# Score matmuls of two heads in the two row halves of TensorE, with q and k laid out by transfers through a DRAM scratch

## The chip, the cores and the metric

The kernel runs on one core of one Trainium2 chip. The metric is device time in microseconds (us) for one execution of the whole program; the profile is one execution on that core. Engines: PE is TensorE (PEld its weight loads), DVE VectorE, ACT ScalarE, POOL GpSimd, SP SyncE, which here issues all DMA transfers.

## The reference

Two attention layers on 16 batches of 512 queries and 120 keys, 512 features, all fp32:

```python
# layer 0: 8 heads of 16, then a feed-forward network; Q = x, K = V = ctx
Qh = (x @ W_q).reshape(b, lq, 8, 16); Kh = (ctx @ W_k)...; Vh = (ctx @ W_v)...
attn = softmax(einsum('bqhd,bkhd->bhqk', Qh, Kh) / 4)
X = x + einsum('bhqk,bkhd->bqhd', attn, Vh).reshape(b, lq, 128) @ W_o
X = relu(X @ w1.T + b1) @ w2.T + b2 + X
# layer 1: one head, unscaled, the context itself as keys and values
out = X + softmax(einsum('brd,bfd->brf', X, ctx)) @ ctx
```

## The kernel before

Everything is held transposed, features on partitions. Matmuls that need fp32 accuracy run as three passes over a high and a low fp32r part (`three_passes`, L683 to L685). The work is a pipeline of steps: step (pair, p) does the late part of batch b (feed-forward network and layer 1) and the early part of batch a = b + 1 (layer 0's attention), and at its end the projections of batch a + 1. `run_steps` lists 17 steps, on every engine in the same order; the order within a step is written out by hand at the end of each engine's `step`. Engines meet at semaphores only, and each runs its own list in order.

On PE a step is: up projection chunk 0, four rank matmul pairs, up chunk 1, four more rank pairs, up 2, transposes of the maxima, up 3, scores 0 to 3, down projection chunk 0, scores 4 to 7, down 1, the weighing of values of even and odd heads (`evens`, `odds`), down 2 and 3, late scores, the output projection, the projections of k, q and v for the next batch, the late transposes, and the output of layer 1.

The scores of layer 0 are made twice. `rank` (L743) computes them with queries on partitions, so that DVE can take the maximum over keys (L522). The negated maxima are transposed on PE (L752), copied by ACT into extra rows of `q_stack` (`stack_maxima`, L394), and `score` (L762) then computes keys x queries with the maximum subtracted, so that ACT's exponential (L399) can follow at once. The operands are stacked: `q_stack` holds for a pair of heads 32 high rows, 32 low rows, 32 high rows again, and 8 rows of maxima; `k_stack` holds high, high and low rows of k, with the rows of the other head of the pair set to zero. So one score matmul contracts over 104 rows. The stacks are built without transfers: ACT rounds k and q by pairs (L343, L360, L362), DVE subtracts (L482, L484, L490), POOL multiplies k by a mask (`build_k`, L302).

`late_exps` (L406) on ACT, `late_maxima` and `late_normalise` on DVE, `late_transpose` (L850) on PE and the late split on DVE are layer 1's softmax. `project_out` writes `early[c]`, from which DVE makes x1.

Of the kernel before, what the change touches and what calls it, by code (L numbers as in the profile page):

```python
# [7 lines left out]
PART = 128  # L8
# [9 lines left out]

STACK = 3 * PAIR_ROWS
STACK_MAX = STACK + HEADS

HEAD_ORDER = [0, 2, 4, 6, 1, 3, 5, 7]
# [9 lines left out]
def cross_attention_ffn_attention(nc, xT_d, ctx_d, ctxT_d, wq_d, wk_d, wv_d, wo_d, w1T_d, b1_d, w2T_d, b2_d,  # L34
# [15 lines left out]
    with ExitStack() as ctx:  # L50
# [14 lines left out]
        wk = sb("wk", [PART, CHUNKS, PROJ])  # L65
        wv = sb("wv", [PART, CHUNKS, PROJ])
        wq = sb("wq", [PART, CHUNKS, PROJ])
        wo = sb("wo", [PROJ, DIM])
# [8 lines left out]
        max_rows = sb("max_rows", [PART, HEADS])  # L77
# [10 lines left out]

        k_parts = sb("k_parts", [STACK, PAIRS, KEYS], fp32r)
        k_stack = sb("k_stack", [PART, HEADS, KEYS], fp32r)  # L90
        v_ones = sb("v_ones", [KEYS, HEADS, PAIR_ROWS])
        q_stack = sb("q_stack", [PART, PAIRS, QUERIES], fp32r)
        neg_max = sb("neg_max", [PART, TILES, STACK_MAX])
# [18 lines left out]
        late_norm = sb("late_norm", [PART, TILES, KEYS])  # L112
# [3 lines left out]
        w1T, w2T = x2T, outT  # L116

# [27 lines left out]
        max_rows_set = sem("max_rows_set")  # L145
        neg_max_cleared = sem("neg_max_cleared")
# [14 lines left out]
        k_built = sem("k_built")  # L161
# [3 lines left out]
        q_stacked = sem("q_stacked")  # L165
# [3 lines left out]
        max_stacked = sem("max_stacked")  # L169
# [50 lines left out]
        def _(sp):  # L220
# [11 lines left out]

            sp.dma_start(wk[:, :, :], wk_d).then_inc(kv_weights_loaded, 16)
# [6 lines left out]
            sp.dma_start(max_rows[:, :], max_rows_d).then_inc(masks_loaded, 16)  # L240
# [7 lines left out]
            load_early_keysT(1)  # L248
            load_late_keysT(0)
            sp.dma_start(w2T[:, :, :], w2T_d).then_inc(ffn_loaded, 16)  # L250
            load_keys(0, 0)
            load_keys(1, 1)

            def step(pair, p, loads=True, last=False):
                b = 2 * pair + p
                if loads:
# [32 lines left out]
        def _(pool):  # L289

            nc.gpsimd.memset(v_ones[:, :, :], 1.0).then_inc(ones_set, 1)
            pool.wait_ge(masks_loaded, 32)
            nc.gpsimd.tensor_copy(k_stack[:, :, :], max_rows[:, :].unsqueeze(2).to_broadcast([PART, HEADS, KEYS])).then_inc(max_rows_set, 1)
            pool.wait_ge(max_rows_set, 1)

            def build_k(n):

                pool.wait_ge(k_split, n + 1)
                stack = k_stack[0:STACK, :, :].rearrange("r (pair odd) k -> r pair odd k", odd=2)
                for odd in range(2):  # L300
                    rows = pair_rows[0:STACK, odd:odd + 1].unsqueeze(2).to_broadcast([STACK, PAIRS, KEYS])
                    nc.gpsimd.tensor_tensor(stack[:, :, odd, :], k_parts[:, :, :].bitcast(fp32), rows, MULT).then_inc(k_built, 1)  # L302
                    pool.wait_ge(k_built, 2 * n + odd + 1)

            build_k(0)
# [7 lines left out]
            def step(pair, p, has_late=True, has_early=True, first=False, has_next=True):  # L313
# [19 lines left out]
                if has_early and has_next:  # L333
                    build_k(a + 1)
# [4 lines left out]
        def _(act):  # L339
            def round_k(n):  # L340
                act.wait_ge(k_mm, n + 1)
                for pair_ in range(PAIRS):
                    last = nc.scalar.copy(k_parts[0:PAIR_ROWS, pair_, :], evens[PAIR_ROWS * pair_:PAIR_ROWS * (pair_ + 1), 0:KEYS])  # L343
                last.then_inc(k_rounded, 1)
# [10 lines left out]
            def stack_q(n):  # L355

                act.wait_ge(q_mm, n + 1)
                for half in range(2):
# [17 lines left out]
            def step(pair, p, has_late=True, has_early=True, first=False, has_next=True):  # L376
# [70 lines left out]
                if has_late:  # L447
                    late_exps()
# [532 lines left out]
```

## Time and profile before

| | |
|---|---|
| median of 3 runs | 727.69 us (727.28 to 731.56) |
| span of the profiled execution | 729.7 us |
| PE busy | 697.9 us, 96% |
| DVE busy | 545.0 us, 75% |
| ACT busy | 368.9 us, 51% |
| POOL busy | 213.3 us, 29% |
| DMA | 48.83 MB, mean 67 GB/s |

The span goes from the first to the last instruction of the profiled execution, the only time of its own that the profile gives. Busy times of engines overlap, and a matmul's record is longer than its share of PE, since matmuls are pipelined: what one costs is read from start to start.

### The profile page before, as it was taken

The page shows a single profiled execution, that of the slowest core. Times are in us where ns is not written, and L with a number is a line of the kernel's source. Part 1 is how long each engine was busy: PE and PEld are TensorE (multiplying, and loading weights), DVE is VectorE, ACT ScalarE, POOL GpSimd, SP SyncE. Part 2 cuts the span into 40 slices and gives each one's busy share as a digit, 9 for nine tenths or more (in the row PEclk, how much of TensorE's full clock was granted, in tenths as well). Part 3 has the DMA queues.
Part 4 walks back from the last instruction along what each step waited for, and adds up shares of the span by engine and source line. Part 5 has one row for each costly group of instructions (what it writes and reads, how often), then busy time and mean ns, then how long its engine had stood idle before and what let it go on. Part 6 is the DMA issues. An engine that isn't in the chain of part 4 may idle for free.

```text
span 729.7 us, 10819 instructions
## 1 busy us (share of the span) xinstructions
PE 697.9 (96%) x3708; PEld 565.2 (77%) x3708; DVE 545.0 (75%) x833; ACT 368.9 (51%) x759; POOL 213.3 (29%) x135
## 2 busy tenths in 40 slices
PE   4569999999999999999999999999999999999996
PEld 4347787878878787887878788787878878787786
DVE  4986887767788777778877777887777788774823
ACT  4436365654636565463656546365654636565321
POOL 1631333332133333213333331333323133330200
PEclk9579999999999999999999999999999999999998
DMA  8110040310404021040402203040220404020011
GB/s 309 50 31 42 14 143 1 89 69 14 142 13 142 0 88 67 13 142 13 142 0 90 66 13 142 10 145 0 85 71 13 142 8 148 1 84 2 28 45 57
DMA packets 20835, 48.83 MB, mean 67 GB/s; under 512 B 2768, under 2 KB 8016, under 8 KB 18640
## 3 DMA queue, kind: packets, MB, share of 16 engines
q1 hardware_dynamic: 20816, 48.58, 19.9%
q8 instruction: 11, 0.18, 0.1%
q14 instruction: 8, 0.07, 0.0%
HBM read 31.79 MB, written 16.78 MB: 67 GB/s over the span
## 4 chain that ended last, share of the span: by engine, by line
PE 92%; DVE 4%; issue 1%; ACT 1%; DMA 1%; POOL 0%; SPq 0%; DVEq 0%; POOLq 0%
PE late L683 17%; PE late L684 17%; PE late L685 17%; PE late L840 8%; PE early L762 4%; PE early L743 4%; PE early L683 3%; PE early L685 3%; PE early L684 3%; PE odds L683 2%; PE odds L685 2%; PE odds L684 2%; PE evens L770 2%; PE odds L770 2%; PE evens L705 2%; PE early L712 2%
## 5 line engine op out<-in xcount | busy, mean ns | idle before, releaser
L331 POOL TENSOR_TENSOR x1T_lo<-x1T,x1T_hi 128x512 fp32r<-128x512 f32 x64 | 82.8, 1324 | 203.9 <-ACT x1T_hi L427 203.9
L310 POOL TENSOR_TENSOR xT_lo<-xT,xT_hi 128x2048 fp32r<-128x2048 f32 x15 | 69.2, 4612 | 233.3 <-DVE xT_hi L504 233.3
L683 PE MATMUL late<-x1T_hi,w1T_hi 128*128 128x512 f32 x256 | 103.3, 404 | 0.4 <-POOL x1T_lo L331 0.3
L684 PE MATMUL late<-x1T_lo,w1T_hi 128*128 128x512 f32 x256 | 101.6, 397 | 0.0
L685 PE MATMUL late<-x1T_hi,w1T_lo 128*128 128x512 f32 x256 | 101.3, 396 | 0.0
L526 DVE TENSOR_TENSOR hT_lo<-hT,hT_hi 128x512 fp32r<-128x512 f32 x64 | 44.0, 687 | 75.0 <-ACT hT_hi L388 75.0
L683 PE MATMUL late<-hT_hi,w2T_hi 128*128 128x512 f32 (+1 forms) x248 | 98.7, 398 | 0.0
L685 PE MATMUL late<-hT_hi,w2T_lo 128*128 128x512 f32 (+1 forms) x248 | 97.2, 392 | 0.0
L684 PE MATMUL late<-hT_lo,w2T_hi 128*128 128x512 f32 (+1 forms) x248 | 96.9, 391 | 0.0
L387 ACT ACTIVATE hT<-late,b 128x512 f32<-128x512 f32 x64 | 44.0, 688 | 95.7 <-PE late L685 95.3
L522 DVE TENSOR_REDUCE neg_max<-early 128x4 f32<-128x480 f32 x128 | 75.1, 650 | 2.7 <-PE early L743 2.2
L399 ACT ACTIVATE probs<-early 120x512 f32<-120x512 f32 x128 | 66.0, 611 | 11.0 <-PE early L762 10.9
L423 ACT CAST attnT_hi<-attnT 128x256 fp32r<-128x256 f32 x32 | 13.0, 405 | 108.3 <-DVE attnT L580 108.3
L683 PEld LDWEIGHTS late<-hT_hi,w2T_hi 128*128 128x128 f32 x248 | 46.7, 188 | 22.7 <-DVE x2T L532 11.7
L840 PEld LDWEIGHTS late<-late_keysT,x2T 128*128 128x128 f32 x496 | 59.9, 191 | 2.6
L840 PE MATMUL late<-late_keysT,x2T 128*128 128x120 f32 x496 | 60.0, 274 | 0.0
L685 PEld LDWEIGHTS late<-x1T_hi,w1T_lo 128*128 128x128 f32 x256 | 48.6, 190 | 11.5
L683 PEld LDWEIGHTS late<-x1T_hi,w1T_hi 128*128 128x128 f32 x256 | 48.5, 189 | 10.6 <-POOL x1T_lo L331 1.3
L532 DVE SCALAR_TENSOR_TENSOR x2T<-late,b,x1T 128x512 f32<-128x512 f32 (+1 forms) x62 | 44.5, 717 | 15.6 <-PE late L685 15.6
L684 PEld LDWEIGHTS late<-x1T_lo,w1T_hi 128*128 128x128 f32 x256 | 48.8, 191 | 9.3
L569 DVE RECIPROCAL swapped_sum<-swapped_sum 128x256 f32<-128x256 f32 x32 | 55.8, 1744 | 0.0
L685 PEld LDWEIGHTS late<-hT_hi,w2T_lo 128*128 128x128 f32 x248 | 46.6, 188 | 10.6
(135 smaller groups left out, 1399.9 us busy)
## 6 DMA issues: line engine op xcount, KB each, us to landing
outT_dram<-outT SPq DMA_DIRECT2D x64, 256.0 KB, 2.2
xT<-xT_dram SPq DMA_DIRECT2D x15, 1024.0 KB, 6.5
early_keysT<-ctxT_dram SPq DMA_DIRECT2D x16, 240.0 KB, 3.1
late_keysT<-ctxT_dram SPq DMA_DIRECT2D x16, 240.0 KB, 2.5
keys<-ctx_dram SPq DMA_DIRECT2D x16, 240.0 KB, 3.5
xT<-xT_dram SPq DMA_DIRECT2D x4, 256.0 KB, 6.5
x2T<-w1T_dram SPq DMA_DIRECT2D x1, 1024.0 KB, 8.5
outT<-w2T_dram SPq DMA_DIRECT2D x1, 1024.0 KB, 11.6
```

The source lines that it names most:

```text
L310: nc.gpsimd.tensor_tensor(xT_lo[:, :, :], xT[p][:, :, :], xT_hi[:, :, :].bitcast(fp32), SUB).then_inc(x_split, 1)
L331: nc.gpsimd.tensor_tensor(x1T_lo[:, c, :], x1T[:, c, :], x1T_hi[:, c, :].bitcast(fp32), SUB).then_inc(x1_split, 1)
L387: nc.scalar.activation(hT[:, c % 2, :], late[c % 2][:, :], ACT.Relu, bias=b1[:, c:c + 1])
L399: nc.scalar.activation(probs[:, HEAD_ORDER[i], :], early[i % 4][0:KEYS, :], ACT.Exp, scale=SCALE).then_inc(exp_done, 1)
L522: nc.vector.reduce_max(neg_max[:, t, at:at + HALF], scores, AX.X, negate=True).then_inc(max_done, 1)
L526: nc.vector.tensor_tensor(hT_lo[:, c, :], hT[:, c % 2, :], hT_hi[:, c, :].bitcast(fp32), SUB).then_inc(h_split, 1)
L532: nc.vector.scalar_tensor_tensor(x2T[:, c, queries], bank[:, 0:width], b2[:, c:c + 1], x1T[:, c, queries], ADD, ADD).then_inc(x2_done, 1)
L569: nc.vector.reciprocal(swapped_sum[:, HALVES[half]], swapped_sum[:, HALVES[half]]).then_inc(inv_swapped, 1)
L683: nc.tensor.matmul(out, w_hi, m_hi, start=first and n == 0, stop=False)
L684: nc.tensor.matmul(out, w_hi, m_lo, start=False, stop=False)
L685: result = nc.tensor.matmul(out, w_lo, m_hi, start=False, stop=last and n == len(pairs) - 1)
L840: last = nc.tensor.matmul(bank[:, n * KEYS:(n + 1) * KEYS], x2T[:, c, t * PART:(t + 1) * PART], late_keysT[:, c, :], start=c == 0 and n == ...
```

## The change

- The heads are grouped by slot: slot s holds head s in rows 0 to 47 and head s + 4 in rows 64 to 111 (high, low, high rows of q, 16 each), with one row of maxima behind each. A score matmul contracts over 49 rows, one in each half of the array's rows, and two are issued in succession into two banks. `k_rank` holds the two heads of a slot block by block, with zeros elsewhere, for the rank matmuls; `k_score` holds them without zeros.
- ACT rounds k and q once over all 128 rows and DVE subtracts once. SP stores these into a DRAM scratch, three copies each, and loads the stacks from there, two transfers for each stack. The columns of W_q and W_k are permuted so that rows of the scratch are contiguous.
- The transposed maxima are copied once by ACT, to `neg_maxT`, and two transfers carry them into rows 48 and 112 of `q_stack`.
- POOL's mask products and most of ACT's copies are gone. The order at the end of a step changes on PE, ACT and DVE, and SP's list gets the new waits and transfers.

```diff
+            def stack_k(n, first_batch=False):
+                sp.wait_ge(k_rounded, n + 1)
+                sp.dma_start(k_scratch[0], k_hi[:, :].bitcast(fp32)).then_inc(k_stored, 16)
...
+                    sp.wait_ge(score_mm, HEADS * n)
+                sp.dma_start(k_scratch[1], k_hi[:, :].bitcast(fp32)).then_inc(k_stored, 16)
+                sp.wait_ge(k_split, n + 1)
+                sp.dma_start(k_scratch[2], k_lo[:, :].bitcast(fp32)).then_inc(k_stored, 16)
+            def stack_q(n):
+                sp.wait_ge(q_rounded, n + 1)
+                for part in (0, 2):
+                    sp.dma_start(q_scratch[part], q_hi[:, :].bitcast(fp32)).then_inc(q_stored, 16)
+                sp.wait_ge(q_split, n + 1)
+                sp.dma_start(q_scratch[1], q_lo[:, :].bitcast(fp32)).then_inc(q_stored, 16)
+            def load_stacks(n):
+                k_rows = k_scratch.rearrange("part (r h) k -> (part r) h k", h=HEADS)
+                q_rows = q_scratch.rearrange("part (r h) q -> (part r) h q", h=HEADS)
+                sp.wait_ge(k_stored, 48 * (n + 1))
+                for i in range(2):
+                    sp.dma_start(k_rank[SECOND * i:SECOND * i + STACK, :, i, :].bitcast(fp32),
+                                 k_rows[:, SLOTS * i:SLOTS * (i + 1), :]).then_inc(k_rank_loaded, 16)
+                sp.wait_ge(q_stored, 48 * (n + 1))
+                for i in range(2):
+                    sp.dma_start(q_stack[SECOND * i:SECOND * i + STACK, :, :].bitcast(fp32),
+                                 q_rows[:, SLOTS * i:SLOTS * (i + 1), :]).then_inc(q_stack_loaded, 16)
+                for i in range(2):
+                    sp.dma_start(k_score[SECOND * i:SECOND * i + STACK, :, :].bitcast(fp32),
+                                 k_rows[:, SLOTS * i:SLOTS * (i + 1), :]).then_inc(k_score_loaded, 16)
+            def load_max(n):
+                sp.wait_ge(maxT_copied, n + 1)
+                for i in range(2):
+                    row = SECOND * i + STACK
+                    sp.dma_start(q_stack[row:row + 1, :, :].bitcast(fp32),
+                                 neg_maxT[SLOTS * i:SLOTS * (i + 1), :].bitcast(fp32)).then_inc(max_loaded, 16)
...
             load_early_keysT(1)
+            stack_k(0, first_batch=True)
+            stack_q(0)
+            load_stacks(0)
             load_late_keysT(0)
             sp.dma_start(w2T[:, :, :], w2T_d).then_inc(ffn_loaded, 16)
+            load_max(0)
             load_keys(0, 0)
             load_keys(1, 1)
+            stack_k(1)
+            stack_q(1)
+            load_stacks(1)
...
+                    load_max(a)
                     sp.wait_ge(late_score_mm, b + 1)
                     load_late_keysT(b + 1)
+                    if loads:
+                        stack_k(a + 1)
+                        stack_q(a + 1)
+                        load_stacks(a + 1)
                     for c in range(CHUNKS):
                         sp.wait_ge(out_done, CHUNKS * b + c + 1)
...
-            def stack_q(n):
+            def round_q(n, first_batch=False):
                 act.wait_ge(q_mm, n + 1)
...
+                nc.scalar.copy(q_hi[:, :], odds[:, :]).then_inc(q_rounded, 1)
...
                     act.wait_ge(maxT_mm, a + 1)
-                    for half in range(2):
-                        nc.scalar.copy(q_stack[STACK:STACK_MAX, 2 * half:2 * half + 2, :],
-                                       evens[STACK:STACK_MAX, :].unsqueeze(1).to_broadcast([HEADS, 2, QUERIES])).then_inc(max_stacked, 1)
+                    if has_late:
+                        act.wait_ge(max_loaded, 32 * a)
+                    nc.scalar.copy(neg_maxT[:, :], evens[0:HEADS, :]).then_inc(maxT_copied, 1)
...
                 if has_late:
                     late_exps()
+                if has_next:
+                    round_k(a + 1)
                 round_x1(0)
                 round_x1(1)
                 if has_late:
                     round_late_probsT()
+                if has_next:
+                    round_q(a + 1)
                 round_x1(2)
                 round_x1(3)
                 if has_next:
-                    round_k(a + 1)
                     copy_v(a + 1)
-                    stack_q(a + 1)
...
                 if has_late:
                     late_maxima()
+                if has_next:
+                    split_k(a + 1)
                 x1(0)
                 x1(1)
...
                     split_late_probsT()
                 if has_next:
-                    split_k(a + 1)
+                    split_q(a + 1)
                 if has_late:
                     for c in range(CHUNKS):
                         out(c)
-                if has_next:
-                    split_q(a + 1)
...
                     if i == 0:
-                        pe.wait_ge(k_built, 2 * a + 2)
                         pe.wait_ge(v_copied, a + 1)
-                    if t == 0:
-                        pe.wait_ge(q_stacked, 2 * a + half + 1)
-                        pe.wait_ge(q_split, PAIRS * a + 2 * half + 2)
+                        pe.wait_ge(k_rank_loaded, 32 * (a + 1))
+                        pe.wait_ge(q_stack_loaded, 32 * (a + 1))
...
+                    slot, rows = h % SLOTS, slice(SECOND * (h // SLOTS), SECOND * (h // SLOTS) + STACK + 1)
+                    if i == 0:
+                        pe.wait_ge(k_score_loaded, 32 * (a + 1))
+                        pe.wait_ge(max_loaded, 32 * (a + 1))
+                    if i >= 4:
+                        pe.wait_ge(exp_done, HEADS * a + (i // 2 * 2) - 2)
+                    nc.tensor.matmul(early[i % 4][0:KEYS, :], k_score[rows, slot, :], q_stack[rows, slot, :],
                                      start=True, stop=True).then_inc(score_mm, 1)
...
-                q_first, q_rest = (range(1), range(1, CHUNKS)) if has_late else (range(CHUNKS), [])
+                if has_next and has_late:
+                    project_q(a + 1, range(1))
+                if has_late:
+                    late_scores(range(3, CHUNKS))
                 if has_next:
-                    project_q(a + 1, q_first)
-                if has_late:
-                    late_scores(range(3, CHUNKS))
+                    project_k(a + 1)
                 for c in range(CHUNKS):
                     project_out(c)
                 if has_next:
-                    project_k(a + 1)
+                    project_q(a + 1, range(1, 3) if has_late else range(CHUNKS))
                 if has_late:
                     late_transpose()
+                if has_next and has_late:
+                    project_q(a + 1, range(3, CHUNKS))
                 if has_next:
-                    project_q(a + 1, q_rest)
                     project_v(a + 1)
```

## Rows read from the trace of the kernel before

**Rows 1.** The chain that ended last, its shares by engine:
```profile
PE 92%; DVE 4%; issue 1%; ACT 1%; DMA 1%; POOL 0%; SPq 0%; DVEq 0%; POOLq 0%
```
**Rows 2.** Timeline, the end of a step; columns: start us, length us, engine, line:
```profile
301.69 0.48 PE L683 MATMUL early<-attnT_hi,wo_hi 128*128 128x512 f32 x1
...
303.93 0.21 ACT L406 ACTIVATION_READ_ACCUMULATOR late_probs<-late,late_neg_max 128x1 f32 x1
...
304.56 1.05 PE L705 MATMUL evens<-early_keysT,wk 128*128 128x120 f32 x8
...
305.45 0.60 PE L850 MATMUL late<-ident,late_norm 128*120 128x128 f32 x4
...
307.98 1.04 PE L712 MATMUL early<-wv,early_keysT 128*120 128x128 f32 x8
...
314.45 1.06 PE L743 MATMUL early<-k_stack,q_stack 96*128 96x240 f32 x8
```
**Rows 3.** Timeline of the next step, ACT, then PE:
```profile
323.30 1.92 ACT L394 CAST q_stack<-evens 8x1024 fp32r<-8x1024 f32 x2
...
325.04 1.09 PE L762 MATMUL early<-q_stack,k_stack 104*120 104x512 f32 x4
...
344.29 0.48 PE L683 MATMUL early<-attnT_hi,wo_hi 128*128 128x512 f32 x1
```
**Rows 4.** Timeline of the same step, second group of scores and weighing of values:
```profile
328.76 1.08 PE L762 MATMUL early<-q_stack,k_stack 104*120 104x512 f32 x4
...
329.68 0.39 PE L683 MATMUL late<-hT_hi,w2T_hi 128*128 128x512 f32 x1
...
332.24 0.40 PE L685 MATMUL late<-hT_hi,w2T_lo 128*128 128x512 f32 x1
...
332.57 1.07 PE L770 MATMUL evens<-probs,v_ones 120*32 120x512 f32 x8
...
333.45 1.04 PE L770 MATMUL odds<-probs,v_ones 120*32 120x512 f32 x8
...
334.42 0.50 PE L683 MATMUL late<-hT_hi,w2T_hi 128*128 128x512 f32 x1
...
334.76 0.39 PE L684 MATMUL late<-hT_lo,w2T_hi 128*128 128x512 f32 x1
```
**Rows 5.** Groups by line of ACT, then DVE: busy us, mean ns, idle before:
```profile
L360 ACT CAST q_stack<-odds 32x512 fp32r<-32x512 f32 x64 | 37.1, 579 | 3.4 <-PE odds L685 2.2
...
L343 ACT CAST k_parts<-evens 32x120 fp32r<-32x120 f32 x64 | 16.0, 250 | 0.6
...
L490 DVE TENSOR_TENSOR q_stack<-odds,q_stack 32x512 fp32r<-32x512 f32 x64 | 43.9, 686 | 4.0 <-ACT q_stack L360 2.0
```
**Rows 6.** The output stores of 256 KB from 300 to 316 us:
```profile
L269 SPq DMA_DIRECT2D outT_dram<-outT x4: 332/344/356, 311.1 to 312.9; - x4
...
DMA to landing us min/median/max: 2.1/2.3/2.9
```
**Rows 7.** DMA issues from 50 to 54 us: KB each, us to landing:
```profile
xT<-xT_dram SPq DMA_DIRECT2D x1, 1024.0 KB, 4.8
early_keysT<-ctxT_dram SPq DMA_DIRECT2D x1, 240.0 KB, 2.5
```
**Rows 8.** Stretches: busy times, then granted clock, DMA share, GB/s:
```profile
17.00:18.00 1.00, 0.50 (x2) 0.53 (x3) 0.15 (x1) 0.95 (x3) 0.00 (x0) 0.58 1.04 432
...
47.10:49.00 1.90, 1.88 (x8) 1.57 (x9) 0.88 (x2) 0.16 (x1) 0.00 (x0) 1.00 0.00 0
...
58.20:61.50 3.30, 3.30 (x9) 2.58 (x9) 2.52 (x5) 0.35 (x1) 0.00 (x0) 0.50 0.00 0
```
**Rows 9.** Timeline of PE at the start, idle time before and its releaser bracketed:
```profile
17.50 2.03 PE L743 MATMUL early<-k_stack,q_stack 96*128 96x240 f32 x8 [2.57 <-ACT q_stack L362]
...
47.12 0.50 PE L683 MATMUL early<-attnT_hi,wo_hi 128*128 128x512 f32 x1 [1.44 <-DVE attnT_lo L584]
...
57.12 1.21 PE L743 MATMUL early<-k_stack,q_stack 96*128 96x240 f32 x8 [1.48 <-POOL k_stack L302]
```

More of the change, by code:

```diff
@@ L291, in _ @@
             nc.gpsimd.memset(v_ones[:, :, :], 1.0).then_inc(ones_set, 1)
[L292 to L305, printed above, removed]
+            nc.gpsimd.memset(k_rank[:, :, :, :].bitcast(fp32), 0.0).then_inc(stacks_set, 1)
+            nc.gpsimd.memset(q_stack[:, :, :].bitcast(fp32), 0.0).then_inc(stacks_set, 1)
+            nc.gpsimd.memset(k_score[:, :, :].bitcast(fp32), 1.0).then_inc(stacks_set, 1)
             def split_x(n, p):
@@ L339, in _, with round_k @@
         def _(act):
-            def round_k(n):
+            def round_k(n, first_batch=False):
                 act.wait_ge(k_mm, n + 1)
-                for pair_ in range(PAIRS):
-                    last = nc.scalar.copy(k_parts[0:PAIR_ROWS, pair_, :], evens[PAIR_ROWS * pair_:PAIR_ROWS * (pair_ + 1), 0:KEYS])
-                last.then_inc(k_rounded, 1)
+                if not first_batch:
+                    act.wait_ge(k_stored, 48 * n)
+                nc.scalar.copy(k_hi[:, :], evens[:, 0:KEYS]).then_inc(k_rounded, 1)
             def copy_v(n, first_batch=False):
@@ L353, in copy_v @@
                 nc.scalar.copy(pairs[:, :, 1, HEAD_DIM:2 * HEAD_DIM], halves[:, :, 1, :]).then_inc(v_copied, 1)
-            def stack_q(n):
+            def round_q(n, first_batch=False):
                 act.wait_ge(q_mm, n + 1)
-                for half in range(2):
-                    for pair_ in range(2 * half, 2 * half + 2):
-                        nc.scalar.copy(q_stack[0:PAIR_ROWS, pair_, :], odds[PAIR_ROWS * pair_:PAIR_ROWS * (pair_ + 1), :]).then_inc(q_rounded, 1)
-                    act.wait_ge(q_rounded, PAIRS * n + 2 * half + 2)
-                    nc.scalar.copy(q_stack[2 * PAIR_ROWS:STACK, 2 * half:2 * half + 2, :],
-                                   q_stack[0:PAIR_ROWS, 2 * half:2 * half + 2, :].bitcast(fp32)).then_inc(q_stacked, 1)
+                if not first_batch:
+                    act.wait_ge(q_stored, 48 * n)
+                nc.scalar.copy(q_hi[:, :], odds[:, :]).then_inc(q_rounded, 1)
             act.wait_ge(wq_loaded, 16)
-            nc.scalar.copy(wq_hi[:, :, :], wq[:, :, :]).then_inc(wq_split, 1)
+            nc.scalar.copy(wq_hi[:, :, :].rearrange("p c (r h) -> p c r h", h=HEADS),
+                           wq[:, :, :].rearrange("p c (h r) -> p c r h", h=HEADS)).then_inc(wq_split, 1)
             for c in range(CHUNKS):
@@ L519, in maxima @@
                     dve.wait_ge(rank_mm, HEADS * a + i + 1)
[L520 to L522 removed]
+                    scores = early[i % 4][:, 0:HALF * KEYS].rearrange("q (s i k) -> q s i k", i=2, k=KEYS)
+                    by_slot = neg_max[:, t, :].rearrange("q (i s) -> q s i", i=2)
+                    nc.vector.reduce_max(by_slot[:, 2 * half:2 * half + 2, :], scores, AX.X, negate=True).then_inc(max_done, 1)
                 def split_h(c):
@@ L704, in project_k @@
                 for c in range(CHUNKS):
-                    last = nc.tensor.matmul(evens[:, 0:KEYS], wk[:, c, :], early_keysT[:, c, :], start=c == 0, stop=c == CHUNKS - 1)
+                    last = nc.tensor.matmul(evens[:, 0:KEYS], wk_by_row[:, c, :], early_keysT[:, c, :], start=c == 0, stop=c == CHUNKS - 1)
                 last.then_inc(k_mm, 1)
@@ L741, in rank @@
                     for n in range(2):
-                        pair_ = 2 * half + n
-                        last = nc.tensor.matmul(early[i % 4][:, 2 * KEYS * n:2 * KEYS * (n + 1)], q_stack[0:STACK, pair_, t * PART:(t + 1) * PART],
-                                                k_stack[0:STACK, 2 * pair_:2 * pair_ + 2, :], start=True, stop=True)
+                        slot = 2 * half + n
+                        last = nc.tensor.matmul(early[i % 4][:, 2 * KEYS * n:2 * KEYS * (n + 1)], q_stack[0:STACK_ROWS, slot, t * PART:(t + 1) * PART],
+                                                k_rank[:, slot, :, :], start=True, stop=True)
                     last.then_inc(rank_mm, 1)
```

110 lines of the change are left out of this document (56 added, 54 removed).

## The prediction

> **What bounds the kernel now.** I read the chain that ended last first: TensorE (PE) holds 92% of it, DVE 4%, ACT and DMA 1% each [rows 1]. So a steady step is a queue of matmuls without holes, and only two things move the end: fewer PE microseconds, or a hole in PE. A step is one batch late and the next one early; the first output projection of two steps starts at 301.69 and 344.29, so a step takes 42.6 us [rows 2, 3]. Next I read the PE rows around the scores and at the end of the step, because each hole opened there is paid in each step. Last I read the transfers, the clock rows and the start. Below, clock readings of one step (301.69 to 314.45, and 323.30 to 325.04) are used as a frame for the step after the change. The sum is made against the profiled span, 729.7 us, which lies 2.0 above the median of the runs, 727.69; I take these 2.0 off at the end. The runs before spread by 0.6%, so about 1% is what can be told from no change.
>
> **Scores in pairs.** Four scores now take 328.76 to 329.68, 0.92 us, 0.23 each [rows 4]. Eight scores in four concurrent pairs would take half, a gain of 0.46 per group of four. The trace has no row halves, but it has column quarters, in the weighing of values: eight records of the even heads start at 332.57 and the odd ones 0.88 later. Entering them costs 332.57 - 332.24 - 0.23 = 0.10; leaving costs 334.42 - 333.45 - 0.88 = 0.09, and then 0.34 instead of 0.23 to the next matmul, 0.11 [rows 4]. So 0.30 per group, twice a step. Bounds of the gain per group: 0.46 (no such cost) to -0.30 (costs, and no concurrency); I take 0.2, as part of the entry hides in a wait below: 0.4 per step. The rank matmuls keep their count and their 240 columns: nothing. The exponentials are awaited by twos; four of them run beside the 12 matmuls of a quarter of the down projection, which still cover them: nothing.
> The Trainium skill bears on both sides of this. "TensorE: Matmul & The Clock Gate" (Part 3) says that matmuls in different row groups run at once, some 4 ns apart; by that alone the gain is 0.9 per step. "TensorEngine Tiling" (Key Properties) says that a change of tiling mode drains the engine, which speaks against the change, and by both it is 0.3. The rows of the column quarters agree with both.
>
> **The maxima by transfer.** Now ACT copies the transposed maxima in two passes from 323.30, and the first score starts at 325.04, right behind the last up projection [rows 3]. After: one copy of 512 columns (0.58, [rows 5]) ends at 323.9; SP wakes and issues two transfers, each occupying it 0.34 [rows 6], the second at about 324.4. They carry 8 KB each, and no row is that small. Nearest: 240 KB lands 2.5 after issue and 1024 KB 4.8 [rows 7], so 2.9 ns per KB and 1.8 fixed; a 256 KB store lands in 2.1 to 2.9 [rows 6]. Landing between 1.4 (2.1 less 256 KB of moving) and 2.5; I take 1.7. The score starts at 326.1 instead of 325.04: a PE hole of 1.1 (0.7 to 1.9). Queued behind it on PE are the down projection and all that follows; ACT's exponentials and DVE wait in turn. It comes in 15 steps.
>
> **q and k through DRAM.** Before, the first rank matmul follows the projections at 314.45 without waiting. The end of the step is re-sorted by the change: k projection (0.89), output projection (2.87), two q chunks (six matmuls, 1.39) stand ahead of the late transposes [rows 2, 4], so PE comes to these at 301.69 + 5.15 = 306.84. On DVE the new k split stands ahead of x1 and waits for ACT's rounding of k, which stands behind the late exponentials, over at 304.14 [rows 2]. 304.14 + 0.25 (k rounded, [rows 5]) + as much for the split + two x1 passes of 0.69 (as long as L490, [rows 5]) + normalisation 0.9 (one such pass and a short reciprocal, an estimate) = about 306.95: PE waits 0.2. Then the transposes (0.35), the last q chunk (0.79 with its entry), done at 308.35. The v projection, as long as k's, ends at 309.0; the late split on DVE only at 309.2, as only four passes of PE cover it now: 0.2 more. Together 0.4 per step (0.1 to 0.6). From the v projection to the first rank PE has 6.47 of work [rows 2], so rank is due at 314.9.
> The q chain: ACT rounds q (0.6) to 309.05, DVE splits it behind the late split (0.7) to 309.8, SP has the first two stores out and issues the third at 310.0. Third of a stream of 256 KB stores: 2.1 to 2.9 [rows 6], I take 2.5. SP waits for all three, then issues two loads of 384 KB at 312.6. By the line through 240 and 1024 KB, 768 KB land 4.05 after the first issue (2.9 if each half has the engines to itself, 6 if the k loads ahead and the stores behind slow them). That is 316.7, with PE's wake 316.8: a hole of 1.9 (0.8 to 3.7), in 14 steps. Behind it on PE stands the whole step; ACT's ReLUs follow PE in order. On SP the output stores, keys, and the next x now stand behind the wait for q; they start some 3 us later, x (4.8 to land, [rows 7]) at about 318, while its rounding on DVE comes only after the last up projection at 325.04 [rows 3]: covered by over 2 us, so it costs nothing; without that cover PE would wait for the low part of x late in the step.
> The Trainium skill, "DMA: Bandwidth & Descriptors" (Rules for kernel authors), says that two transfers to disjoint partition halves serialise, since both use all 16 engines. By that 4.05 holds; without it the hole would be 0.75 and the total 16 us less. No row of before shows a pair of halves.
>
> **The clock.** A PE hole can cost twice. After 2.57 idle before 17.50 the granted clock fell (0.58 in the next stretch). After 1.48 idle before 57.12 it stood at 0.50, 1.2 GHz, from 58.2 to 61.5. After 1.44 idle before 47.12 it held at 1.00, 2.4 GHz [rows 8, 9]. In 3.3 us at half clock PE does 1.65 of full-speed work, so a fall costs 1.6. The rank hole of 1.9 lies between 1.48 and 2.57, which both fell, but 1.44 did not: three in four steps, 1.2 per step (0 to 3.2, if both holes bring one each).
>
> **What is removed.** The ACT copies, DVE splits of quarters and the POOL products that built q_stack and k_stack stood off the chain, which gives ACT and DVE 5% in all, most of it at the start [rows 1]. Worth 0 per step. Narrower transposes: between 0 and 0.2, taken as 0.
>
> **The start.** The first rank waited until 17.50, with q projected at 14.93 [rows 9]. After: rounded, split, stored, loaded (0.7 + 0.7 + 0.4 + 2.5 + 4.05 = 8.4) it comes at about 23: +5.5. In the same step the q projection, which filled the wait for the attention output before 47.12, now stands behind the output projection: 47.12 + 5.5 + 2.9 + 2.8 + 8.4 = 66.7 for the next rank, instead of 57.12 [rows 9]: +9.6 in all, and a fall of the clock: 11 (6 to 16).
>
> **Sum.** Per step 1.9 + 0.4 + 1.2 + 1.1 - 0.4 = 4.2; times 14 = 58.8. The last early step has no q chain: 0.7. With the start 70.5. 729.7 + 70.5 - 2.0 = **798 us**.
>
> **Rivals.**
> *The clock holds.* A hole of under 2 us is not far from the 1.44 that cost nothing. Then 14 x 1.2 less: 781. Chance 0.2.
> *Loads beside other traffic are slower.* k loads of 480-byte runs, late output stores and scratch stores share the queue; rank's hole 3.7, and two falls in most steps: 2.6 more per step, 834. For it: a store in a stream lands up to 2.9. Against: reads are first in line. Chance 0.2.
> *No concurrency.* The pairs run one after the other and pay the drains: 1.0 more in 15 steps, 813. Chance 0.1. Against it stand the column quarters.
> *Not slower.* The fixed part of a landing is small. The point from which it decides is 0.7 us: then the maxima land before the score is due, the third store lands 2.15 after issue (768 KB in a stream from 309.2) and the loads 2.95, so rank's hole is 0.5, and with the 0.4 ahead of it is paid back by pairs at their full 0.9. The start alone is left, 9.6 less 1.5 on each of its two chains: 734. Against it: the line through the two loads gives 1.8 fixed. Chance 0.05.
> The forecast has 0.45, with its own range 782 to 816.
>
> **Range and chances.** Bounds taken together reach from 743 to 886; such agreement of all terms is unlikely. 762 to 835 leaves out the "not slower" case, the longest loads, and the cheap end of the clock case: under 2 in 10. Faster than 720: 0.02 (that rival, with the start hidden too). Within 1%: 0.03. Slower: 0.95.
>
> **What would show it.** In the profile after: rank matmuls with idle time ahead released by the q load, 1.9 mean; scores with idle released by the maxima's transfer, 1.1; PE busy below 92% of the span; slices of the granted clock below 9 all along; pairs of scores starting together. Wrong would be: q loads landing under 3 us after issue, a clock that stays full, or a wait for x_lo that I hold to be covered.

## The result, and the profile after

| | before | after |
|---|---|---|
| median (runs) | 728.24 us (4; 727.28 to 731.56) | 873.19 us (4; 871.70 to 874.94) |
| span of the profiled execution | 729.7 us | 871.7 us |
| PE busy | 697.9 us, 96% | 735.6 us, 84% |
| DMA | 48.83 MB | 83.11 MB |

The ratio is 1.197, 95% interval 1.195 to 1.200: slower, as forecast, but by 145 us where 70 were forecast. 873 lies outside the range of 762 to 835.

The chain that ended last, its shares by engine; it answers to [rows 1]:

```profile
PE 66%; DMA 21%; SPq 3%; DVE 3%; ACT 3%; issue 3%; ACTq 0%; DVEq 0%
```

DMA had 1% of the chain and now has 21%. PE has fallen from 92% to 66%: it is no longer a queue without holes. The rest of this section finds the holes in one steady step. Timeline of PE (start, length, engine, line, and in brackets the idle time before it with its releaser; a row at the edge of a view counts only the matmuls inside it); it answers to [rows 2 to 4]:

```profile
383.42 0.96 PE L795 MATMUL early<-k_rank,q_stack 112*128 112x240 f32 x3 [5.08 <-DMA q_stack<-q_scratch]
...
393.09 0.60 PE L804 MATMUL evens<-ident,neg_max 128*8 128x128 f32 x4
...
397.67 0.73 PE L816 MATMUL early<-q_stack,k_score 49*120 49x512 f32 x4 [1.18 <-DMA q_stack<-neg_maxT]
398.33 0.50 PE L737 MATMUL late<-hT_hi,w2T_hi 128*128 128x512 f32 x1
398.67 0.39 PE L738 MATMUL late<-hT_lo,w2T_hi 128*128 128x512 f32 x1
...
401.00 0.39 PE L739 MATMUL late<-hT_hi,w2T_lo 128*128 128x512 f32 x1
401.32 0.72 PE L816 MATMUL early<-q_stack,k_score 49*120 49x512 f32 x4
...
416.78 1.06 PE L759 MATMUL evens<-early_keysT,wk_by_row 128*128 128x120 f32 x8
...
421.86 0.60 PE L904 MATMUL late<-ident,late_probs 128*120 128x128 f32 x4
...
423.86 0.50 PE L737 MATMUL late<-late_probsT_hi,keys_hi 120*128 120x512 f32 x1
...
434.48 2.03 PE L795 MATMUL early<-k_rank,q_stack 112*128 112x240 f32 x8 [4.76 <-DMA q_stack<-q_scratch]
...
440.51 0.73 PE L795 MATMUL early<-k_rank,q_stack 112*128 112x240 f32 x5
```

Rank to rank a step takes 434.48 - 383.42 = 51.1 us instead of 42.6. In a step two rows carry a bracket: the first score waits 1.18 for the maxima, rank 4.76 for the q load. From the first row of the end of the step to the first output matmul it is 423.86 - 416.78 = 7.08, as before the change [rows 2: 307.98 + 0.79 - 301.69], so nothing is lost there.

The chain of waits from the last q projection to the rank matmul (start, length, what):

```profile
422.93 0.24 PE odds L739
...
423.19 0.59 ACT q_hi L413
...
424.64 2.92 DMA q_scratch<-q_lo
...
427.58 0.31 SPq L273
...
427.93 6.42 DMA q_stack<-q_scratch
434.35 0.14 issue
434.48 1.61 PE early L795 x6
```

The last store takes 2.92, and from the issue of the first load at 427.58 to the first rank matmul it is 6.9. Here is what the transfers do meanwhile, and what PE's clock does (busy times of PE, PEld, DVE, ACT and POOL, then granted clock, DMA share, GB/s); it answers to [rows 8]:

```profile
426.80:429.70 2.90, 2.90 (x13) 2.03 (x11) 0.85 (x2) 0.00 (x0) 0.11 (x1) 1.00 0.61 162
429.70:434.40 4.70, 0.02 (x1) 0.00 (x0) 0.00 (x0) 1.26 (x2) 0.00 (x0) 0.80 1.02 182
434.50:439.00 4.50, 4.50 (x15) 3.92 (x16) 2.95 (x5) 0.00 (x0) 0.00 (x0) 0.50 1.08 331
439.50:443.00 3.50, 3.50 (x21) 3.00 (x20) 2.06 (x4) 1.26 (x2) 0.00 (x0) 1.00 0.48 199
```

In the second row PE does nothing, the DMA engines are busy all the time (share 1.02), and yet they move 182 GB/s; in the third, with other transfers, the same share moves 331. In that third row PE works at half clock: the first to the second rank group takes 440.51 - 434.48 = 6.03 instead of 3.68 before the change (314.45 [rows 2] to 318.13).

DMA issues (KB each, median us from issue to landing, that is, until all of it has arrived), which answer to [rows 6, 7]:

```profile
outT_dram<-outT SPq DMA_DIRECT2D x64, 256.0 KB, 6.9
xT<-xT_dram SPq DMA_DIRECT2D x15, 1024.0 KB, 8.6
q_stack<-q_scratch SPq DMA_DIRECT2D x32, 384.0 KB, 5.6
q_scratch<-q_hi SPq DMA_DIRECT2D x32, 256.0 KB, 2.4
q_scratch<-q_lo SPq DMA_DIRECT2D x16, 256.0 KB, 2.9
```

What was issued behind the q loads (outputs, x) lands late too, but no matmul waits for it.

At the start, which answers to [rows 9]:

```profile
27.91 1.39 PE L795 MATMUL early<-k_rank,q_stack 112*128 112x240 f32 x5 [13.27 <-DMA q_stack<-q_scratch]
...
75.38 1.82 PE L795 MATMUL early<-k_rank,q_stack 112*128 112x240 f32 x7 [6.46 <-DMA q_stack<-q_scratch]
```

The sum over the profiled spans: the second rank starts 18.3 later (75.38 - 57.12); fourteen steps from it to the last rank take 717.2 instead of 598.3, 119 more or 8.5 each; the end behind the last rank takes 4.8 more. Together 142.0, which is 871.7 - 729.7. Of the 8.5, rank's hole is 4.9 (all 16 sum to 88.1; less the two at the start, 68.4, by 14), the clock 2.3 (6.0 instead of 3.7 from the first to the second rank group), the maxima's hole 1.35, the scores -0.24; 0.2 remain unassigned.

### The profile page after: what moved, and what is told of

The parts are those of the page before. It is cut to its first block, busy times and chain, and to the rows that moved or that the text cites. A ratio compares the mean times of both kernels' runs of the same rounds, so it can differ in the third digit from the quotient of the medians.

```text
span 871.7 us, 10773 instructions
## 1 busy us (share of the span) xinstructions
PE 735.6 (84%) x3708; PEld 574.6 (66%) x3708; DVE 475.6 (55%) x721; ACT 276.9 (32%) x615; POOL 189.1 (22%) x105
## 2 busy tenths in 40 slices
DMA packets 45524, 83.11 MB, mean 95 GB/s; under 512 B 18113, under 2 KB 24897, under 8 KB 41793
## 4 chain that ended last, share of the span: by engine, by line
PE 66%; DMA 21%; SPq 3%; DVE 3%; ACT 3%; issue 3%; ACTq 0%; DVEq 0%
PE late L737 12%; DMA q_stack<-q_scratch 12%; PE late L738 11%; PE late L739 11%; PE late L894 6%; DMA q_scratch<-q_lo 5%; PE early L795 5%; DMA q_stack<-neg_maxT 3%; PE early L816 2%; PE early L737 2%; PE early L739 2%; PE early L738 2%; PE odds L737 2%; PE odds L739 2%; PE odds L738 2%
## 5 line engine op out<-in xcount | busy, mean ns | idle before, releaser
L386 POOL TENSOR_TENSOR x1T_lo<-x1T,x1T_hi 128x512 fp32r<-128x512 f32 x64 | 88.2, 1400 | 246.0 <-ACT x1T_hi L478 246.0
L795 PE MATMUL early<-k_rank,q_stack 112*128 112x240 f32 x256 | 50.5, 359 | 88.1 <-DMA q_stack<-q_scratch 88.1
L737 PE MATMUL late<-x1T_hi,w1T_hi 128*128 128x512 f32 x256 | 112.6, 440 | 0.6 <-POOL x1T_lo L386 0.6
L795 PEld LDWEIGHTS early<-k_rank,q_stack 112*128 112x128 f32 x256 | 46.2, 263 | 95.9 <-issue 94.5
L738 PE MATMUL late<-x1T_lo,w1T_hi 128*128 128x512 f32 x256 | 109.1, 426 | 0.0
L739 PE MATMUL late<-x1T_hi,w1T_lo 128*128 128x512 f32 x256 | 108.1, 422 | 0.0
L737 PE MATMUL late<-hT_hi,w2T_hi 128*128 128x512 f32 (+1 forms) x248 | 101.8, 411 | 0.0
L737 PEld LDWEIGHTS late<-x1T_hi,w1T_hi 128*128 128x128 f32 x256 | 55.0, 215 | 12.9 <-POOL x1T_lo L386 1.4
L739 PEld LDWEIGHTS late<-x1T_hi,w1T_lo 128*128 128x128 f32 x256 | 53.1, 207 | 13.6
L738 PEld LDWEIGHTS late<-x1T_lo,w1T_hi 128*128 128x128 f32 x256 | 54.4, 213 | 10.9
```

The source lines that it names most:

```text
L386: nc.gpsimd.tensor_tensor(x1T_lo[:, c, :], x1T[:, c, :], x1T_hi[:, c, :].bitcast(fp32), SUB).then_inc(x1_split, 1)
L737: nc.tensor.matmul(out, w_hi, m_hi, start=first and n == 0, stop=False)
L738: nc.tensor.matmul(out, w_hi, m_lo, start=False, stop=False)
L739: result = nc.tensor.matmul(out, w_lo, m_hi, start=False, stop=last and n == len(pairs) - 1)
L795: last = nc.tensor.matmul(early[i % 4][:, 2 * KEYS * n:2 * KEYS * (n + 1)], q_stack[0:STACK_ROWS, slot, t * PART:(t + 1) * PART], k_rank[: ...
```

## The experiments

Each kernel is the changed one with an edit, unless said otherwise. The edits are shown shortened: casts, semaphore increments and parts of long lines are left out, and comments added. Two questions: what sets the time of the q load, and what each hole costs.

**e1: k loads first.** k_score is loaded before q is stored, so that q's loads are the last.

```diff
-            stack_q(a + 1)
-            load_stacks(a + 1)
+            load_k(a + 1)      # k_rank, k_score
+            stack_q(a + 1)
+            load_q(a + 1)
```

> The loads of k_rank and k_score (runs of 480 bytes) are issued ahead of the stores of q instead of around the loads of q; nothing else moves. Theory 1 (the loads of q are slow because of the company on the queue: k_score's small pieces and the output stores right behind): about 1 us of the excess is k_score's, so the two loads of q land in about 4.6 and 5.6 us instead of 5.6 and 6.6, the hole before rank shrinks from 4.9 to about 3.9, and the time falls by about 14 to 860. Theory 2 (the loads of q are slow by themselves: 96 rows of 8 KB, read from a scratch just written): landing stays within 0.3 us, the time stays within 5 us of 873.

Measured: 877.10 us (875.57 to 878.29), ratio 1.201 [1.198, 1.205]; the q loads land in 5.6 as before the edit. The company of k_score is not the cause.

**e2: q alone.** As e1, and the first output store waits until rank has run, so that nothing is issued behind the q loads.

```diff
-                        sp.wait_ge(out_done, CHUNKS * b + c + 1)
+                        if loads and c == 0:
+                            sp.wait_ge(rank_mm, HEADS * (a + 1) + 3)
+                        else:
+                            sp.wait_ge(out_done, CHUNKS * b + c + 1)
```

> As e1_k_first, and the output stores with all that follows them on SP wait until the third rank matmul pair has been issued, so that the loads of q have the queue to themselves. Theory 1: 768 KB land in about 4.05 us as the line through the loads of before says, the hole before rank is 2.1 to 2.4, and with part of the clock the time is 810 to 835. Theory 2: the second load still lands in over 5.5 us, the hole stays over 4.3, the time over 855.

Measured: 876.23 us (874.94 to 878.38), ratio 1.200 [1.196, 1.203]. DMA issues of e2:

```profile
outT_dram<-outT SPq DMA_DIRECT2D x64, 256.0 KB, 2.2
xT<-xT_dram SPq DMA_DIRECT2D x15, 1024.0 KB, 6.6
q_stack<-q_scratch SPq DMA_DIRECT2D x32, 384.0 KB, 5.6
```

The output stores are back at 2.2, so their 6.9 was the queue behind q. The q loads keep their 5.6: they are slow by themselves, and slow down what follows, not the reverse.

**f1: runs of 2 KB.** A row of the scratch gets 16 more columns, so that no two rows of 2 KB are contiguous.

```diff
-    (3, PROJ, QUERIES), fp32, kind="Internal").ap()
+    (3, PROJ, QUERIES + 16), fp32, kind="Internal").ap()[:, :, 0:QUERIES]
```

> The rows of q's scratch get 64 bytes of padding, so that a row of q_stack is loaded from four separate runs of 2 KB instead of one of 8 KB; the same bytes in the same number of transfers. Theory R (the loads are slow because each is few long pieces, 48 rows of 8 KB on 16 engines): the second load lands in 4 to 5 us instead of 6.6, the hole before rank falls to 3.4 or less, and with part of the clock the time is 825 to 850. Rivals (the scratch was just written; or the 96 destination partitions limit): landing and time stay, 873 within 5.

Measured: 875.41 us (873.82 to 877.22), ratio 1.199 [1.195, 1.202]; landing 4.5 / 5.6 / 7.0 (min, median, max), where the changed kernel has 4.5 / 5.6 / 6.9. No effect.

**f2: old rows.** Two scratches in turn; the loads read the one stored a step before, so q_stack holds the q of another batch.

```diff
-    stack_q(a + 1)
-    load_stacks(a + 1)
+    stack_q(a + 1, p)
+    load_stacks(a + 1, 1 - p)
```

> Two scratches for q, used in turn; the loads read the one that was written a step earlier, so q_stack holds the previous batch's q from the third batch on (this part of the result is changed). Theory S (the loads are slow because they read rows that were stored just before): the second load lands in under 5 us and the time is 825 to 850. If the source's age plays no part: landing within 0.3 us of after, time 873 within 5.

Measured: 872.51 us (872.48 to 873.57), ratio 1.195 [1.192, 1.199]; landing 4.3 / 5.6 / 7.0. That the rows have just been written is not the cause.

**g1: all 128 partitions.** The same 768 KB, laid out over 128 partitions; the layout is no longer that of the heads.

```diff
-    for i in range(2):
-        sp.dma_start(q_stack[SECOND * i:SECOND * i + STACK, :, :], q_rows[:, SLOTS * i:SLOTS * (i + 1), :])
+    for s in (slice(0, 2), slice(2, 3)):
+        sp.dma_start(q_stack[:, s, :], q_scratch[s].rearrange("part row q -> row part q"))
```

> The two q loads carry the same 768 KB in rows of 2 KB, but to 128 partitions (512 KB to slots 0 and 1, 256 KB to slot 2) instead of 48 and 48; the layout is then no longer that of the heads. Theory P (a transfer to few partitions is slow): they land some 4.0 us after issue (a line through the 240 KB and 1024 KB loads of the kernel before), rank starts 2.4 us sooner in each step, 873 - 14 x 2.4 = 840 us, less if the clock then holds in some steps. Theory D (reading the scratch back is slow whatever the destination): 5.6 us, 870 to 877 us.

**g2: 96 partitions.** Two transfers of two slots each, to partitions 0 to 95.

```diff
+    q_by_half = q_scratch.rearrange("part (x h) q -> (part x) h q", h=SLOTS)
+    for s in range(0, SLOTS, 2):
+        sp.dma_start(q_stack[0:2 * STACK, s:s + 2, :], q_by_half[:, s:s + 2, :])
```

> The same 768 KB from the same scratch, in two transfers of two slots to 96 partitions each, instead of two transfers of four slots to 48 partitions; the second half of the heads then lies in rows 48 to 95, not 64 to 111. Theory P: landing between the 5.6 us of the 48 rows and the 4.0 us expected of 128 rows, 4.5, rank some 1.5 us sooner, 873 - 14 x 1.5 = 852 us. Theory D: 5.6 us, 870 to 877 us.

**g3: half the bytes.** Slots 0 and 1 alone, to the same 48 + 48 partitions.

```diff
-    sp.dma_start(q_stack[SECOND * i:SECOND * i + STACK, :, :], q_rows[:, SLOTS * i:SLOTS * (i + 1), :])
+    sp.dma_start(q_stack[SECOND * i:SECOND * i + STACK, 0:2, :], q_rows[:, SLOTS * i:SLOTS * i + 2, :])
```

> Only slots 0 and 1 of each half are loaded, 192 KB to 48 partitions twice; heads 2, 3, 6 and 7 are computed from old rows of zeros. If the time goes by bytes (2.0 us fixed, as the shortest transfers take, and 3.6 to 4.4 us for 768 KB), the loads land 3.8 to 4.2 us after issue, rank starts 1.8 to 2.2 us sooner, 873 - 14 x 2 = 845 us. If it is a time for each transfer that does not hang on its size: 5 us or more, 865 us or more.

**g4: high rows ahead.** q_hi is stored once; its four transfers to 16 partitions each go ahead of the wait for the low rows.

```diff
+    sp.wait_ge(q_stored, 16 * (n + 1))
+    for part in (0, 2):
+        for i in range(2):
+            load_q(i, part, 0)      # 16 partitions, 128 KB
+    sp.wait_ge(q_lo_stored, 16 * (n + 1))
+    for i in range(2):
+        load_q(i, 1, 1)
```

> The high rows of q are stored once and loaded from that one copy (four transfers of 128 KB to 16 partitions each), while the low rows are still being stored; only the low rows, 256 KB in two transfers to 16 partitions, are loaded behind the last store. If the time goes by bytes, the end of the loads moves forward by about as much as the first 512 KB start sooner, 2 us: 873 - 14 x 2 = 845 us. Theory P (fewer partitions are slower still): 16 partitions take longer than 48 for the same bytes, landing at 6 us or more, no gain or a loss, 870 to 900 us.

| | us | ratio [95%] | landing, min / median / max | rank waits in all |
|---|---|---|---|---|
| after | 873.19 | 1.197 [1.195, 1.200] | 4.5 / 5.6 / 6.9 | 88.1 |
| g1, 128 partitions | 826.24 | 1.132 [1.129, 1.136] | 3.5 / 3.8 / 4.3 | 49.0 |
| g2, 96 partitions | 846.11 | 1.160 [1.156, 1.163] | 3.7 / 4.6 / 5.5 | 64.7 |
| g3, half the bytes | 808.99 | 1.108 [1.101, 1.116] | 2.8 / 3.3 / 3.9 | 42.3 |
| g4, 16 partitions | 869.06 | 1.188 [1.183, 1.193] | 3.1 / 4.5 / 5.9 | 80.3 |

The waits of PE in g1 (waiter, releaser: us in total, times, longest), the load in one of its steps (start, length, what), and the waits of PE in g4:

```profile
PE early L795 <- DMA q_stack<-q_scratch: 49.0, 16, 10.6
```

```profile
355.63 0.39 SPq L273
...
356.06 3.89 DMA q_stack<-q_scratch
359.95 0.14 issue
```

```profile
PE early L802 <- DMA q_stack<-q_scratch: 80.3, 16, 13.2
```

The same bytes land the sooner the more partitions they go to: 5.6 (48 each), 4.6 (96), 3.8 (128); in one steady step the last of them lands 6.8, 5.8 and 4.3 after the first issue. It is not the number of pieces: f1 and g1 move the same 83.11 MB in the same 50131 packets. g3 shows that the rest is by bytes: 384 KB less shorten rank's hole from 4.9 to 1.9 per step ((42.3 - 11.6 - 3.6) / 14), 7.7 ns per KB where the line of the prediction had 2.9. g4, with two thirds of the bytes issued ahead of the wait for the last store, gains 0.5 per step ((80.3 - 13.2 - 6.0) / 14 = 4.4) instead of 2: from first issue to last landing its loads take 7.7 in a steady step (424.97 to 432.63). That its transfers to 16 partitions are slower still fits this, but they also run beside that store, and none lands as late as the 6 expected (5.9 at most). Theory P holds, theory D falls. g1 and g3 came out lower than the 840 and 845 expected: the start is shorter too (the second rank comes at 69.99 and 70.16 instead of 75.38), the clock costs less (below), and g3's hole fell by 2.9 where 2 were expected.

**e3: the hole filled.** 18 matmuls of the up projection's shape, whose result is dropped, stand in rank's hole; work is added, and only the clock can pay for it.

```diff
...
+    for _ in range(18):
+        nc.tensor.matmul(late[1][:, :], w1T_hi[:, 0, 0:PART], x1T_hi[:, 0, :], start=True, stop=True)
     for i in range(4):
         rank(i)
```

> 18 matmuls of 512 columns whose result nobody reads (4.2 us at full clock) are put on PE between up(0) and the first rank matmul, where PE otherwise idles 4.9 us. Theory A (the hole costs a second time through the granted clock): the clock stays at 1.00, rank and up(1) take 3.7 us instead of 6.0, 2.3 less in each of 14 steps, so about 841. Theory B (rank and up(1) are slow after the hole for another reason, such as the loads that go on beside them): no change, 873, or slower if the added matmuls outlast the hole.

Measured: 840.45 us (837.10 to 842.45), ratio 1.152 [1.148, 1.156]. Timeline of PE in e3:

```profile
412.45 4.37 PE L936 MATMUL late<-x1T_hi,w1T_hi 128*128 128x512 f32 x18
...
417.79 1.13 PE L795 MATMUL early<-k_rank,q_stack 112*128 112x240 f32 x8 [0.97 <-DMA q_stack<-q_scratch]
421.56 0.61 PE L795 MATMUL early<-k_rank,q_stack 112*128 112x240 f32 x4
```

The hole with its filling is still 417.79 - 412.45 = 5.3 long, so the loads are no sooner. But with 0.97 of it idle, the granted clock is 1.00 from 417.8 to 421.5, the first to the second rank group is 3.77 instead of 6.03, and 33 us come back over the steps: that part of the loss was the clock's.

g3 prices one fall, since its holes lie near 2 us. Timeline of PE in g3, two steps:

```profile
354.87 1.13 PE L795 MATMUL early<-k_rank,q_stack 112*128 112x240 f32 x8 [1.58 <-DMA q_stack<-q_scratch]
358.64 1.06 PE L795 MATMUL early<-k_rank,q_stack 112*128 112x240 f32 x8
...
494.81 1.34 PE L795 MATMUL early<-k_rank,q_stack 112*128 112x240 f32 x8 [1.95 <-DMA q_stack<-q_scratch]
500.14 1.06 PE L795 MATMUL early<-k_rank,q_stack 112*128 112x240 f32 x8
```

After 1.58 idle the second group follows at 3.77, after 1.95 at 5.33: a fall costs 1.56 here. Of the 14 steady steps of g3, with holes of 1.58 to 2.19, ten paid for a fall and four didn't (1.58, 1.65, 1.78, 2.03). In the changed kernel, after 4.5 to 5.2, it costs 2.1 to 2.6.

**e4: maxima ahead of the third ReLU.** ACT copies the transposed maxima before, not behind, `relu(2)`.

```diff
-    for c in range(3):
+    for c in range(2):
         relu(c)
     stack_maxima()
+    relu(2)
     relu(3)
```

> ACT copies the transposed maxima ahead of the third ReLU instead of behind it, so SP starts the transfer of the maxima about 1.0 us earlier. If the hole before the scores is the transfer's latency behind ACT's copy, it shrinks from 1.2 to about 0.2, 1.0 in 15 steps: about 858. If the scores wait for something else (the ReLU that is now later, or the down projection), the time stays within 5 of 873.

Measured: 867.32 us (866.34 to 871.93), ratio 1.190 [1.185, 1.195]. Waits of PE in e4; before the edit this row had 21.3 in 16:

```profile
PE early L817 <- DMA q_stack<-neg_maxT: 11.7, 16, 3.4
```

The hole falls by 0.6 per step, from 1.18 to 0.56, and not by the 1.0 expected: the copy can't start before PE's transposes are done, so it moves by less than the ReLU's length. That the scores wait for the transfer behind the copy is shown by this. But the time falls by 6 us and not by 15 times 0.6, for behind the same hole of 4.9 before rank the first to the second rank group now takes 6.33 on average instead of 6.02. In the step that starts at 432.90 the clock stands at 0.50 up to 438.0, for 5.1 us, where the changed kernel had 4.5. So half of a step's gain went back to the clock; why it stays low for longer is not shown.

**f3: both chains hidden.** q is projected ahead of the last quarter of the down projection and stored and loaded beside it; the transposes of the maxima stand in the middle of `up(2)`; e4's edit; k comes last.

```diff
     down(2)
+    project_q(a + 1, range(CHUNKS))
     down(3)
...
+    project_v(a + 1)
+    project_k(a + 1)
```

> The same transfers, hidden: all of q is projected right after down(2), rounded and split while DVE does the attention's division, stored and loaded ahead of the k transfers; v and k are projected behind the late transposes; the maxima are transposed inside up(2) and copied ahead of the third ReLU. Theory (the two transfers on PE's path and the clock behind them are the whole loss of a step): the holes before rank and before the scores are under 0.3, a step takes 42.5 to 43.2, and the time is 740 to 760, the start's 10 to 20 us being left. Rival (the stacks through DRAM cost a step something else, such as contention of transfers with x, keys or the output): over 780.

Measured: 767.59 us (765.78 to 768.25), ratio 1.051 [1.047, 1.054]. PE rows with idle time in one step of f3:

```profile
382.50 1.16 PE L806 MATMUL early<-k_rank,q_stack 112*128 112x240 f32 x8 [0.26 <-DMA k_rank<-k_scratch]
389.13 0.60 PE L815 MATMUL evens<-ident,neg_max 128*8 128x128 f32 x4 [0.38 <-DVE neg_max L587]
418.41 0.65 PE L917 MATMUL late<-ident,late_probs 128*120 128x128 f32 x4 [0.35 <-DVE late_probs L611]
426.65 1.16 PE L806 MATMUL early<-k_rank,q_stack 112*128 112x240 f32 x8 [0.23 <-DMA k_rank<-k_scratch]
```

Both holes are gone, 106 of the 145 us with them, although the q loads still land in 5.8. The time lies 8 above the 740 to 760 expected. A step takes 44.15: 1.5 over that of before, of which these rows show 1.0 (a new wait at each place where something was moved up); the second rank starts at 70.99 instead of 57.12. Of the 36.5 us that are left between the profiled spans, 22.3 are the fourteen steps and 13.9 the start. The scores gain too little to pay for either.

**f4: heads of one half next to each other.** As f3, with another order of the heads.

```diff
-HEAD_ORDER = [0, 4, 2, 6, 1, 5, 3, 7]
+HEAD_ORDER = [0, 2, 4, 6, 1, 3, 5, 7]
```

> As f3_hidden, but the heads are scored in the order 0, 2, 4, 6, 1, 3, 5, 7, so that neighbours stand in the same row half except the second and third of each four; same transfers, same count. If two row halves do run at once, a group of four takes 0.69 plus the way in and out instead of 0.46 plus these: 0.2 per group, 0.4 to 0.5 per step, 6 to 8 over f3_hidden. If they do not, the time is that of f3_hidden within 2.

Measured: 768.97 us (766.07 to 770.50), ratio 1.054 [1.050, 1.058]; a group of four takes 393.19 - 392.53 = 0.66, as in f3 and in the changed kernel. The order makes no difference that can be seen, which by the expectation speaks against two halves that work at once in pairs. Yet a group of four takes 0.66 and not the 0.92 of [rows 4] in all three traces, less than four times the 0.23 from one 512-column matmul to the next. What can be seen to overlap is the weight loads: those of the four scores took 0.88 before the change and take 0.28 after it (PEld rows of both):

```profile
328.53 0.88 PEld L762 LDWEIGHTS early<-q_stack,k_stack 104*120 104x120 f32 x4
```

```profile
401.32 0.28 PEld L816 LDWEIGHTS early<-q_stack,k_score 49*120 49x120 f32 x4 [0.36 <-issue]
```

Which matmuls overlap stays open.

## Why the prediction was right and wrong

**Right: the kind of loss.** Slower, by PE holes in front of rank and of the scores, with no gain from the work taken off ACT, DVE and POOL: their busy times fell by 92, 69 and 24 us and the time rose.

**Wrong: the load.** The step that failed is "768 KB land 4.05 after the first issue". From first issue to landing it was 6.8, and to rank 6.9 (427.58 to 434.35 and 434.48). All ahead of it was nearly right: the third store issued 7.86 behind the first row of the end of the step (forecast 8.3), its landing 2.9 (2.5), the loads issued at 10.8 (10.9), rank due at 12.94 (13.2). The line of 2.9 ns per KB went through two loads to all partitions [rows 7], and in g1, whose loads go to all partitions, it nearly holds: 359.95 - 355.63 = 4.3 from first issue to landing. But each half of q_stack has 48 partitions, and there a KB costs 2.6 times as much (7.7 against 2.9): the line was carried over to transfers of another width, and no row of before showed one. My rival "loads beside other traffic are slower" went the right way for the wrong reason: e1 and e2 take the traffic away, and the landing stays at 5.6.

The Trainium skill, "SBUF — State Buffer" (Door 1: The DMA port swizzle, and The DMA setup-cost knee), says that a transfer reaches SBUF through the ports of its partitions: any range within the lower or the upper 64 reaches at most 8 of 16, 16 partitions reach 4. It gives 189 to 196 GB/s for 32 or 64 partitions and 328 for 128, at 1 MiB. The order of g1, after and g4 agrees, as do 182 GB/s at full DMA share. Worked from its asymptote of 218 GB/s and 2 us, an estimate, 768 KB take 5.6; the trace has 6.8 for the two, and the measurement decides. The rule that the prediction cited, that two halves serialise, fits the trace (the first load lands 4.6 after its issue, the second 6.4 after its own); the mistake was to give each half the rate of the full width. The traces show what the width does to the time; that the ports are the reason is what the Trainium skill says, and no run here tests it by itself.

**Wrong by size: the clock.** Forecast 1.2 per step: a fall worth 1.6 in three of four. Measured 2.3, in every step. The hole was 4.9 and not 1.9; the clock fell behind it each time and stood at 0.50 up to 439.0, 4.5 us of work. For holes of the length that I forecast both guesses were good: g3 has 1.56 a fall, in ten steps of 14.

**Wrong by size: the start.** Forecast 11, measured 18.3 by the second rank. The first rank came at 27.91, not 23: the last store landed in 4.5 (2.5 forecast), with w1T (issued at 8.34, 9.1 to land) and the stores of k still under way on the same queue, and the loads 7.1 after the first issue (20.66 to 27.77; 4.05 forecast). The next chain, in series with it, paid the slow load again. The last early step, forecast at 0.7, cost 4.8: it holds the maxima's hole and also the fall of the clock behind the last q load, which the forecast had counted with the 14 steps. Another 1.2 is a fall of the clock behind a hole of 1.40 in front of the output matmuls at 830.80 (0.63 from there to 835.0); before the change the same hole of 1.40 stood ahead of 690.01, and the clock stayed at 1.00.

**Right: the maxima.** Hole 1.1 forecast; 1.18 idle, 1.35 from transposes to scores (4.58 against 3.23). Two transfers of 8 KB with a row each land 1.84 behind the second issue (forecast 1.7, a choice between 1.4 and 2.5); each issue occupies SP for 0.62 and not 0.34. **Off by 0.16: the scores.** 0.66 for four, a gain of 0.26 where concurrent pairs were to gain 0.46; 0.09 to enter, and 0.11 more than 0.23 to the second matmul behind them, as with the column quarters [rows 4]. Over both groups, entry and exit in, 0.24 per step instead of 0.4. That pairs run at once, the mechanism of this term, is not shown (f4). **Missed, small: the holes at the end of the step.** 0.4 forecast, none measured. (The terms of "done at 308.35" add up to 308.2; nothing hangs on it.) **Right: the cover of x.** It lands in 8.6, and in the steady steps no matmul waits for its low part.

By terms, per step, forecast and measured: rank's hole 1.9 and 4.9; holes ahead of it 0.4 and 0; clock 1.2 and 2.3; maxima 1.1 and 1.35; scores -0.4 and -0.24. The load is most of the miss: with g1's, rank's hole is 2.4 in a steady step and the time 826, which takes back 47 of the 75 us between forecast and result. Of the other 28, 19 are g1's steps of 48.3 (746.23 - 69.99 over 14), 5.6 over those of before where 4.2 were forecast: its clock fell in every step, behind holes of 2.2 to 2.7.

## What to carry to other kernels

Price a transfer by the partitions that it touches, not by its bytes alone, and take the line for it from transfers of the same width; if a trace has none, widen the slow end of the range for it (here a KB cost 2.6 times as much at 48 partitions). A round trip through DRAM on the path of the bound engine costs a store, a load and a clock: here 4.9 of hole drew 2.3 more behind it, so ask of every new hole whether the clock held behind one of its length. Between 1.4 and 2.0 it went both ways here, so such a hole needs a chance and not a yes or no. Before a matmul is sped up, compare what the whole step can gain (0.24 us here) with what its operands' new layout has to wait for.

## What the runs showed that I had not expected

- Busy DMA engines need not move much: 182 GB/s at share 1.02 in the load to 48 partitions, 331 in the stretch behind it and 432 in [rows 8] at about the same share. The share says that the engines are occupied, the GB/s what comes of it.
- A slow load delays what is queued behind it: output stores 6.9 instead of 2.2 us, and 2.2 again in e2.
- Adding 18 matmuls to each step made the kernel 33 us faster (e3).
- A hole made shorter can be paid back elsewhere: e4 took 0.6 of idle time out of a step, and the step became 0.3 shorter.
